# A sandwich of attention and mixture of experts: the dense stage in another order, unused products at two borders, writes of zeros asked for by ScalarE

**Profile.** How to read it: one execution, slowest core, us unless ns; L and a number is a source line. 1 busy time by engine, 2 the same in 40 slices (tenths; PEclk the granted TensorE clock), 3 DMA queues, 4 the chain that set the end, 5 groups by cost and what they waited for, 6 DMA issues and landing times.

```text
span 565.4 us, 11836 instructions
## 1 busy us (share of the span) xinstructions
PE 516.8 (91%) x3606; PEld 397.6 (70%) x3606; DVE 416.3 (74%) x1063; ACT 344.6 (61%) x704; POOL 314.5 (56%) x339
## 2 busy tenths in 40 slices
PE   8967889899999998888989999979999999999994
PEld 3744455646565645337868888869999999999983
DVE  4989868888888776678844764646888886666866
ACT  3353665687569556785545335446878876666644
POOL 4732733492347222340577777605866788887663
PEclk9999999999999999997989999889999999999999
DMA  8453570636063604080024633558899988888985
GB/s 294 162 158 115 189 225 1 188 120 186 2 186 126 208 23 127 3 264 0 31 90 162 218 146 136 190 160 216 183 228 218 245 136 143 132 150 157 286 200 198
DMA packets 68060, 87.67 MB, mean 155 GB/s; under 512 B 6624, under 2 KB 59552, under 8 KB 68000
## 3 DMA queue, kind: packets, MB, share of 16 engines
q1 hardware_dynamic: 53408, 67.48, 38.1%
q0 software_dynamic: 14160, 19.05, 18.7%
q10 hardware_dynamic: 432, 0.39, 0.2%
HBM read 35.25 MB, written 38.86 MB: 131 GB/s over the span
## 4 chain that ended last, share of the span: by engine, by line
PE 38%; DVE 5%; issue 3%; ACT 3%; POOL 2%; DMA 2%; SPq 0%; POOLq 0%; ACTq 0%; DVEq 0%
PE gate_ps L2186 11%; PE y_ps L2209 7%; PE y_ps L2160 5%; PE gate_ps L1093 4%; PE up_ps L1093 3%; PE m_ps L2109 2%; PE up_ps L2197 1%; PE up_ps L2198 1%; ACT yst L1711 1%; PE gate_ps L2213 1%; POOL xs_dram L1604 1%; PE m_ps L2077 1%; PE y_ps L1093 1%; DMA ring<-acc_dram 1%; DMA acc_dram<-yout,row_of 1%
## 5 line engine op out<-in xcount | busy, mean ns | idle before, releaser
L1616 POOL DMA_INDIRECT acc_dram<-yout,row_of x77 | 122.1, 1585 | 56.5 <-ACT yout L1741 29.3
L816 DVE TENSOR_REDUCE nmax<-a_ps 128x2 f32<-128x768 f32 (+3 forms) x88 | 96.2, 1121 | 14.8 <-PE a_ps L984 14.5
L679 ACT ACTIVATE probs<-a_ps 128x1024 f32<-128x1024 f32 (+1 forms) x96 | 81.6, 883 | 30.9 <-PE a_ps L1009 26.3
L571 POOL TENSOR_SCALAR_AFFINE_SELECT probs<-probs 128x256 f32<-128x256 f32 (+1 forms) x96 | 47.3, 502 | 87.5 <-ACT probs L679 87.4
L2186 PE MATMUL gate_ps<-w_all,rxT_hi 128*128 x316 | 78.6, 331 | 3.5 <-DVE rxT_lo L1951 2.2
L1604 POOL DMA_INDIRECT xs_dram<-xrow,idx x64 | 66.3, 1036 | 21.9 <-issue 17.0
L2209 PE MATMUL y_ps<-w_all,hT_hi 128*128 x237 | 56.9, 309 | 0.3 <-DVE hT_lo L2001 0.2
L2186 PEld LDWEIGHTS gate_ps<-w_all,rxT_hi 128*128 128x128 f32 x316 | 52.6, 191 | 5.3 <-issue 5.1
L979 PE MATMUL a_ps<-KTt,QT 96*128 96x128 bf16 (+3 forms) x256 | 49.2, 300 | 6.2 <-ACT probs L679 1.8
L1989 DVE TENSOR_TENSOR h<-rsilu,gate_ps 128x176 f32<-128x176 f32 x79 | 26.6, 337 | 38.4 <-ACT rsilu L1726 37.9
L1009 PE MATMUL a_ps<-QT,KTt 99*128 99x512 bf16 (+3 forms) x256 | 48.0, 301 | 4.6 <-DVE nmax L816 1.7
(11 more groups left out here) (346 smaller groups left out, 1368.9 us busy)
## 6 DMA issues: line engine op xcount, KB each, us to landing
xin<-xs_dram SPq DMA_DIRECT2D x79, 136.5 KB, 3.5
xs_dram<-zeros SPq DMA_DIRECT2D x7, 1365.0 KB, 7.0
w_all<-in_wex_dram SPq DMA_DIRECT2D x16, 480.0 KB, 3.7
KTt<-parts SPq DMA_DIRECT2D x42, 128.0 KB
QT<-parts SPq DMA_DIRECT2D x39, 128.0 KB
acc_dram<-zeros SPq DMA_DIRECT2D x6, 640.0 KB, 8.0
ring<-acc_dram SPq DMA_DIRECT2D x18, 128.0 KB
acc_dram<-yst SPq DMA_DIRECT2D x4, 512.0 KB, 2.6
```

Of the source, the lines that this page charges most:

```text
L571: pool.affine_select(out=pr, in_=pr, pattern=[[0, nh], [1, P]], compare_op=ALU.is_ge, fill=0.0, base=0, channel_multiplier=-1).then_inc(ma ...
L679: nc.scalar.activation(dst, src, ACT.Exp, scale=float(DH) ** -0.5).then_inc(a_act, 1)
L816: nc.vector.tensor_reduce(nmax[:, i, h:h + nh].rearrange("p (b h) -> p b h", h=hb), src, AX.X, ALU.max, negate=True).then_inc(a_dve, 1)
L1616: pool.indirect_dma_start(out=acc[a][:, :], out_offset=bass.IndirectOffsetOnAxis(ap=row_of[:, p:p + 1].bitcast(mybir.dt.uint32), axis=0), ...
```

**Old kernel.**

| | before |
|---|---|
| time, median of 3 runs | 568.9 us (567.65 to 571.11) |
| the profiled execution: time / span | 567.13 us / 565.4 us |
| busy: PE, DVE, ACT, POOL | 91%, 74%, 61%, 56% |
| PE busy, 50 to 200 us (attention) | 139.3 of 150 us |
| ACT busy, 50 to 200 us | 102.0 of 150 us |
| granted PE clock, 260 to 270 us | 0.71 |
| granted PE clock, 290 to 300 us | 0.84 |
| PE busy, 300 to 350 us (dense stage) | 49.3 of 50 us |
| PE busy, 350 to 375 us | 21.7 of 25 us, clock 0.93 |
| PE busy, 400 to 565 us (pages) | 155.5 of 165 us |

**Computes.**

```python
x = x + layernorm(attn(layernorm(x), Wq, Wk, Wv, Wo))
h = layernorm(x)
p, idx = top_k(softmax(h @ gate_w.T), 4);  p = p / p.sum()
shared = (silu(h @ Sg.T) * (h @ Su.T)) @ shared_down.T * sigmoid(h @ shared_gate_vec.T)
sparse = sum over e of combine[:, e] * ((silu(h @ G[e].T) * (h @ U[e].T)) @ D[e].T)
x = x + layernorm(shared + sparse)
```

**Change tried.** The writes of zeros are asked for by ScalarE instead of SyncE, behind its copy of the same `mturn`. TensorE gets 8 unused products behind the attention block and 4 ahead of the page loop. The second late normalisation stands ahead of scatter 3 instead of 5. The scaled copy of a batch's sum stands behind the high part of the next batch's first hidden tile, and the last one in two halves behind the first pages. The first expert's weights are split one step later.

```diff
--- before.py
+++ after.py
@@ -35,7 +35,7 @@
 PACE = 2
 PACE_FROM = 2
 TAILS = 3
-WARM, KEEP = 22, 3
+WARM, KEEP, BRIDGE, BRIDGE_IN = 22, 3, 8, 4
 SPLIT = 4
 ROUTED = ("eprob", "prob", "count", "more", "same", "crest", "comb", "mask16", "top", "big")
 SLOTTED = ("key", "cmp", "rank")
@@ -432,16 +432,6 @@
             sp.dma_start(ids[:], ids_in).then_inc(ids_in_sem, 16)
             sp.dma_start(t["raw0"][:], wsh_in[0]).then_inc(t["raw0_in"], 16)
 
-            def zero(j):
-
-                rows = slice(j * ZPAGES * P, min(PAGES, (j + 1) * ZPAGES) * P)
-                half = t["acc"][1 + j // 4]
-                tiles = slice(j % 4 * ZACC * P, min(NT + 1, (j % 4 + 1) * ZACC) * P)
-                for to, n in ((t["xs"][rows, :], XROW), (half[tiles, :], D)):
-                    count = to.shape[0] // P
-                    sp.dma_start(to.rearrange("(n p) d -> p n d", p=P),
-                                 zeros[:, 0:n].unsqueeze(1).to_broadcast([P, count, n])).then_inc(t["xs_zeroed"], 16)
-
             def emit(seg, item, a, p, m):
                 kind = item[0]
                 if kind == "mturn":
@@ -451,10 +441,6 @@
                     for part in range(MR):
                         sp.dma_start(QT[SR + part:SR + part + 1, a % 2, g * OCT:(g + 1) * OCT, :],
                                      nT[part * OCT:(part + 1) * OCT, :]).then_inc(nrows_in[g], 16)
-                    if a == 0 and g == 0:
-                        sp.wait_ge(zeros_set, 3)
-                        sp.dma_start(t["acc"][0][NT * P:, :], zeros[:, 0:D]).then_inc(t["xs_zeroed"], 16)
-                    zero(2 * a + g)
                 elif kind == "hput":
                     c = item[1]
 
@@ -583,6 +569,16 @@
                 nc.scalar.copy(w0_hi[:, 0, :, w], ws_pair[:, 0, :, w]).then_inc(w_hi, 1)
 
             x_all = t["x"]
+
+            def zero(j):
+
+                rows = slice(j * ZPAGES * P, min(PAGES, (j + 1) * ZPAGES) * P)
+                half = t["acc"][1 + j // 4]
+                tiles = slice(j % 4 * ZACC * P, min(NT + 1, (j % 4 + 1) * ZACC) * P)
+                for to, n in ((t["xs"][rows, :], XROW), (half[tiles, :], D)):
+                    count = to.shape[0] // P
+                    act.dma_start(to.rearrange("(n p) d -> p n d", p=P),
+                                 zeros[:, 0:n].unsqueeze(1).to_broadcast([P, count, n])).then_inc(t["xs_zeroed"], 16)
 
             def emit(seg, item, a, p, m):
                 kind = item[0]
@@ -661,6 +657,10 @@
                     elif a:
                         act.wait_ge(nrows_in[1], a * 16 * MR)
                     nc.scalar.copy(nT[:], a16[0:MR * OCT, unit(seg, item), 0:S]).then_inc(a_act, 1)
+                    if a == 0 and item[1] == 0:
+                        act.wait_ge(zeros_set, 3)
+                        act.dma_start(t["acc"][0][NT * P:, :], zeros[:, 0:D]).then_inc(t["xs_zeroed"], 16)
+                    zero(2 * a + item[1])
                 elif kind == "score":
                     q, u = item[1:]
                     wait_unit(act, seg, item)
@@ -1085,6 +1085,8 @@
                     ins.then_inc(a_ready, 1)
 
             run(pe, emit)
+            for n in range(BRIDGE):
+                unused()
 
 
 def products(nc, out, left, right, first, last):
@@ -1426,13 +1428,13 @@
         y_scaled = sem("y_scaled")
         out_stored = t["out_stored"]
 
-        EXPERT0 = 17
+        EXPERT0 = 18
 
         NSTEP = B * SH
 
         LATE_X = 4
         TURN_L, RANK1, TABLE = 5, 10, 14
-        NORM_AT = (0, 5)
+        NORM_AT = (0, 3)
         NEXT_X = {LATE_X: 1, 9: 2, 16: 3}
 
         block = ctx.enter_context(nc.Block())
@@ -1680,11 +1682,25 @@
                     nc.scalar.copy(xT_hi[:, q % 2], m_ps[:, q % 2, 0:D].rearrange("p (k n) -> p k n", k=KT)
                                    ).then_inc(r_xhi, 1)
 
+            def shared_out(i, tiles):
+
+                act.wait_ge(down_done, (i + 1) * SH)
+                if i >= 2:
+                    act.wait_ge(ysh_stored[i % 2], 16 * (i // 2))
+                act.wait_ge(t["sig_ready"], 1 if i == 0 else 2)
+                for s in tiles:
+                    row = ORDER_S[i] * TB + s
+                    ins = nc.scalar.activation(yst[:, i % 2, s, :], y_ps[:, s, :], ACT.Copy, scale=comb[:, row, E:GC])
+                if s == TB - 1:
+                    ins.then_inc(y_copied, 1)
+
             activate(0)
             for n in range(NSTEP):
                 act.wait_ge(hid_done, n + 1)
                 rows = slice(0, FHALF if n % SH == SH - 1 else P)
                 nc.scalar.copy(hid_hi[rows, n % 2, :], hid[rows, n % 2, :]).then_inc(hid_hi_done, 1)
+                if n and n % SH == 0:
+                    shared_out(n // SH - 1, range(TB))
                 if n in NEXT_X:
                     x2_high(NEXT_X[n])
                 if n + 1 < NSTEP:
@@ -1699,26 +1715,17 @@
                     nc.scalar.copy(logT[:], m_ps[:, 0, :]).then_inc(logT_copied, 1)
                 if n == TURN_L + 1:
                     exponentials(nc, act, t, 1)
-                if n % SH == SH - 1:
-
-                    i = n // SH
-                    act.wait_ge(down_done, n + 1)
-                    if i >= 2:
-                        act.wait_ge(ysh_stored[i % 2], 16 * (i // 2))
-                    act.wait_ge(t["sig_ready"], 1 if i == 0 else 2)
-                    for s in range(TB):
-                        row = ORDER_S[i] * TB + s
-                        ins = nc.scalar.activation(yst[:, i % 2, s, :], y_ps[:, s, :], ACT.Copy,
-                                                   scale=comb[:, row, E:GC])
-                    ins.then_inc(y_copied, 1)
                 if 0 <= n - EXPERT0 < early:
                     expert_high(n - EXPERT0)
                     expert_tail_high(n - EXPERT0)
             rows_high(0)
             rows_high(1)
+            shared_out(B - 1, range(0, TB // 2))
 
 
             for p in range(PAGES + 2):
+                if p == 1:
+                    shared_out(B - 1, range(TB // 2, TB))
                 if 0 <= p < PAGES:
                     act.wait_ge(r_gu, p + 1)
                     if p >= 2:
@@ -2163,6 +2170,9 @@
                 ins.then_inc(down_done, 1)
             turn_in(0)
             turn_in(1)
+            for n in range(BRIDGE_IN):
+                nc.tensor.matmul(up_ps[:, 0, :], ident16[:], ident16[:].unsqueeze(1).to_broadcast([P, S // P, P]),
+                                 start=True, stop=True)
 
 
             pe.wait_ge(tab_ready, 1)
```

**Effect.** New time over old: 1.0608, so slower.

The kernel after takes 603.37 us (600.59 to 606.28) against 568.77 us (566.86 to 571.11). The ratio is 1.0608, 95% interval 1.0578 to 1.0638, so the change costs about 34.6 us.

What follows compares the result with a forecast made beforehand. TensorE was taken to set the time, busy over 85% of nearly every stretch. Gains at its borders less +2.0 us for the zeros summed to -8.7 us; with +1.2 us for scatters, 561.4 us was predicted, range 556.5 to 567.0.

Steps and rivals of the forecast that it cites:

- the price of the zeros: Attention block: ScalarE issues 17 zero writes at up to 0.70 us among exponentials that feed TensorE; mostly hidden, +2.0 us.
- the ring of three banks: Attention block: was to hide most of ScalarE's time for issuing the zero writes, leaving +2.0 us.
- worst case: Strongest way to no gain: up to 12 us of ScalarE's zero writes in full, scatters holding the pages; 570 us.
- ScalarE's own time: Attention block: ScalarE's time to issue 17 zero writes, up to 12 us, most of it hidden; +2.0 us.
- The unused products behind the attention block: Behind the attention block: eight unused products fill TensorE's 2.00 us gap; -2.8 us if the clock holds.
- The second late normalisation, two scatters earlier,: Dense stage: the normalisation waits behind five scatters, moments ready at 281.99, GpSimd beginning at 284.35; -2.2 us.
- The borders between batches: Scaled copy of 1.57 us precedes the next hidden tile's high part; -0.3 us each twice, -3.6 us the third time.
- The last border: At the last batch border: the scaled copy at 375.84 moves behind the first pages; -1.5 us.
- The scatters holding the first pages: Start of the pages: GpSimd's scatters, about 1.3 us each, may hold the first pages back; +1.2 us.

**Why the prediction was wrong.**

561.4 us was predicted, a gain of 7.4 us; the kernel lost 34.6 us and took 603.37 us. **The main cause is the place of the zeros in the order of transfers.** Asked for by ScalarE, about 2 MB of zeros for each group of heads are asked for ahead of, or beside, the small transfers of the row maxima, which SyncE can ask for only when ScalarE's copy has ended. TensorE then waits eight times for them, 25.6 us in all instead of 0.9 us, and drops to its lower clock again and again (mean 0.93 in the attention stage). The same products take 15.2 us longer, 12.7 us of it behind the first write of zeros. With the zeros back on SyncE and all else of the change kept the kernel took 563.05 us. With the zeros left on SyncE but asked for ahead of the maxima, in the kernel before, it took 609.39 us.

- **The step that failed** is the price of the zeros: "Against it ScalarE now issues 17 zero writes at up to 0.70 us ... Most hides behind the ring of three banks: +2.0 us." It counted ScalarE's time alone, even in its worst case (12 us, 570 us in all), and put the delay of other transfers at nothing without a reason. That ScalarE's time isn't where the loss lies is shown by its size: in the kernel after, the 17 requests took 12.3 us in all, as in the worst case, and the attention stage grew by 40.1 us. Moved alone, the zeros took the kernel to 608.09 us, 6.9% more. The profile of before had the numbers. A write of zeros takes 7.6 us (median) from request to landing, and at the first place the scores start 1.3 us after the last request for the maxima, and 0.88 us of that is already a wait for them, so there was nothing to spare. Only the order on SyncE kept the two apart. The Trainium skill, "DMA: Bandwidth & Descriptors", section "Issuing engines are not separate DMA queues", says that transfers started by ScalarE, SyncE or GpSimd run on the same 16 engines and interleave; the traces agree in that the zeros held up the maxima almost as long from the other engine's queue (27.0 us of waits with the zeros on ScalarE, in the kernel before) as from their own (31.6 us with them ahead on SyncE).
- **ScalarE's own time** was the right thing to fear at a smaller scale. When ScalarE asked for the zeros behind the first exponential of each half of the heads, with the maxima landed, the kernel took 572.02 us, 9.0 us more than with SyncE asking. In the attention stage waits for exponentials were 3.8 us more and TensorE's busy time 5.7 us more (other waits were less), 2.7 us of the latter ahead of the first zero. The +2.0 us were too low for this as well, and the gain was gone.
- **The unused products behind the attention block** were to give 2.8 us. Measured with the zeros back on SyncE: 2.5 us. From the last transposes of `attn` to the first gate product it takes 6.67 instead of 9.14 us, and the 24 products ahead of the gate products keep the full clock (2.9 instead of 4.7 us).
- **The second late normalisation, two scatters earlier,** was to give 2.2 us and gave 0.5 us (22.11 to 21.60 us between the first gate product and the next transposes). GpSimd did stop waiting for scatters (2.36 to 0.19 us behind the moments), but the moments came 0.85 us later after that gate product, and the power function took 1.85 instead of 1.05 us. The wait went as forecast, but these two delays took back 1.65 of its 2.17 us.
- **The borders between batches** were to give 4.2 us. From those transposes to the start of the last step's down products it took 81.93 instead of 86.11 us, 4.2 us less. That the number came out is in part luck, as it includes a wait that the sum left out: the first experts' weights, one step later, now hold VectorE at the last step, and TensorE waits 1.95 instead of 0.74 us there. So all else between those marks gave 5.4 us, and that wait took back 1.2 us.
- **The last border** was to give 1.5 us and gave 0.9 us (3.81 to 2.91 us from those down products to the first page product). The four unused products ahead of the page loop stand in this stretch, and no run shows their part by itself.
- **The scatters holding the first pages** (+1.2 us) did not come: TensorE waited 0.18 us for page rows. The page loop took 187.45 against 187.00 us. With this term, and without the +2.0 us for the zeros, the forecast for the dense stage and the pages was 9.5 us; they gave 7.6 us (8.1 us less 0.5 us). The whole kernel without the move of the zeros lies within the predicted range, at 563.05 us; but that range was for a kernel with the move in it.

**What to carry to other kernels.**

Who asks for a large transfer matters less than what it overtakes. Before a request moves to another engine, list the small transfers that the old order kept ahead of it, and how soon each is waited for: moved alone, seventeen writes that nobody in the attention block waits for cost about 38 us here, because eight times three transfers of 8 rows each, which TensorE was about to need, came in behind writes that take 7.6 us to land. And where the urgent transfer has to await a result while the large one doesn't, give the large one a later place in the program, or a wait of its own.

**What the runs showed of the hardware.**

A request is not of constant length. With writes of zeros under way, one request for a transfer of the maxima took SyncE 1,352 ns (median) instead of 652 ns. Single requests for zeros reached 2.26 us on ScalarE, and 2.66 us on SyncE (with the zeros ahead of the maxima) where the longest had been 0.73 us in the kernel before. This is time taken from the asking engine's stream: with ScalarE asking behind an exponential, a request of 2.08 us left ScalarE's next exponential 1.55 us late.

Waits for transfers cost TensorE twice. In the kernel after, the mean granted clock of the 4 us behind a wait for the maxima was 0.50 to 0.78 for six of the eight waits (at the second of them it had fallen already, behind another wait of 3.14 us). Behind the other two, of 2.60 and 1.77 us, it stayed 1.00. Before, it was 1.00 behind the one wait, of 0.88 us. With the zeros ahead of the maxima on SyncE, the four products behind a wait of 6.63 us took 1.89 us where they took 1.35 us before. The Trainium skill, "TensorE: Matmul & The Clock Gate", section "HAM oscillation — how this bites in real kernels", describes a kernel whose waits for transfers send the array back to its lower clock each time; the traces agree for most of the waits here, not for all, and the longer products are 12.7 us of the 36.9 us that the attention stage lost behind the first write of zeros.

The stretch ahead of the first write of zeros isn't the same in every run. The copy of the first maxima began at 47.45 us before, at 48.55 us with the zeros back on SyncE and at 50.66 us after, where the clock had dipped to 0.63 and 0.52 from 32 to 36 us and to 0.57 from 46 to 50 us. In the other three kernels measured it began at 48.16 to 49.44 us, also behind a dip of the clock. No instruction that any of them moves or adds runs there; with one profile of each, this part (up to 3.2 us) is left unexplained.
